# Conv attention: the key's tap products from ScalarE to GpSimd, and two VectorE operations in another form

### What is the reference?

```python
def _L1_attn_ref(x, Wq, bq, Wk, bk, Wv, bv, Wo, bo, conv_w, conv_b):
    Q, K, V = ...                                  # (b, h, s, dh), from the layer norm of x
    scores = jnp.einsum('bhqd,bhkd->bhqk', Q, K) / np.sqrt(dh)
    x = scores.transpose(0, 2, 1, 3).reshape(b * s, h, s)
    x = lax.conv_general_dilated(x, conv_w, window_strides=(1,), padding=[(1, 1)],
                                 dimension_numbers=('NCW', 'OIW', 'NCW'))
    x = x + conv_b[None, :, None]
    scores = x.reshape(b, s, h, s).transpose(0, 2, 1, 3)
    weights = jax.nn.softmax(scores, axis=-1)
    out = jnp.einsum('bhqk,bhkd->bqhd', weights, V).reshape(b, s, e)
    return out @ Wo.T + bo
```

### Which lines change?

The left and the right tap product of each key after the first go from ScalarE to GpSimd, each with a semaphore of its own. The two planes of `tap_of` now hold the left and the right product of one chunk, no longer one product of each of two chunks. ScalarE's two key copies of a head move from ahead of the high halves of units 2 and 5 to behind those of units 1 and 2. VectorE's product of the group's sum with the inverse, and the layer norm's apply for later batches, are written as `scalar_tensor_tensor` in place of `tensor_tensor` and `tensor_scalar`. Declarations and the counts at the end are cut from the diff.

```diff
@@ -2013,13 +2013,19 @@
                         g.wait_ge(key_low.sem, key_low.at(at - DC))
                         g.tensor_scalar(KC[:, ch, :], K[b % 2][:, ch, 1:S + 1], taps[:, ch, 3 * h + 1:3 * h + 2], 1.0,
                                         ALU.mult, ALU.mult).then_inc(tap_one.sem, 1)
+                        g.wait_ge(tap_two.sem, tap_two.at(seen - 1))
+                        g.tensor_scalar(tap_of[:, 0, :], K[b % 2][:, ch, 0:S], taps[:, ch, 3 * h:3 * h + 1], 1.0,
+                                        ALU.mult, ALU.mult).then_inc(tap_left.sem, 1)
+                        g.wait_ge(tap_three.sem, tap_three.at(at - 1))
+                        g.tensor_scalar(tap_of[:, 1, :], K[b % 2][:, ch, 2:S + 2], taps[:, ch, 3 * h + 2:3 * h + 3],
+                                        1.0, ALU.mult, ALU.mult).then_inc(tap_right.sem, 1)
                         g.wait_ge(tap_one.sem, tap_one.at(seen))
-                        g.wait_ge(tapped.sem, tapped.at(2 * seen - 1))
-                        g.tensor_tensor(KC[:, ch, :], KC[:, ch, :], tap_of[:, ch, :], ALU.add)\
+                        g.wait_ge(tap_left.sem, tap_left.at(seen))
+                        g.tensor_tensor(KC[:, ch, :], KC[:, ch, :], tap_of[:, 0, :], ALU.add)\
                             .then_inc(tap_two.sem, 1)
                         g.wait_ge(tap_two.sem, tap_two.at(seen))
-                        g.wait_ge(tapped.sem, tapped.at(2 * seen))
-                        g.tensor_tensor(KC[:, ch, :], KC[:, ch, :], tap_of[:, ch, :], ALU.add)\
+                        g.wait_ge(tap_right.sem, tap_right.at(seen))
+                        g.tensor_tensor(KC[:, ch, :], KC[:, ch, :], tap_of[:, 1, :], ALU.add)\
                             .then_inc(tap_three.sem, 1)
 
                 def low(hh):
@@ -2200,17 +2206,6 @@
             @block.scalar
             def _(a):
 
-                def tap(hh, ch, k):
-                    b, h = hh // H, hh % H
-                    if h == 0:
-                        a.wait_ge(k_ready.sem, k_ready.at(4 * b + 4))
-                    if k == 0:
-                        a.wait_ge(tap_three.sem, tap_three.at(DC * (hh - 1) + ch + 1))
-                    else:
-                        a.wait_ge(tap_two.sem, tap_two.at(DC * (hh - 1) + ch + 1))
-                    a.activation(tap_of[:, ch, :], K[b % 2][:, ch, k:S + k], ACT.Copy,
-                                 scale=taps[:, ch, 3 * h + k:3 * h + k + 1]).then_inc(tapped.sem, 1)
-
                 def high(hh, ch):
                     a.wait_ge(scored.sem, scored.at(TB * (hh - 1)))
                     a.wait_ge(tap_three.sem, tap_three.at(DC * hh + ch + 1))
@@ -2284,7 +2279,6 @@
                 high(0, 1)
                 for j in range(TB):
                     queries(0, j)
-                tap(1, 0, 0)
                 a.wait_ge(v_scaled.sem, v_scaled.at(5))
                 values_high(0, 0)
 
@@ -2300,18 +2294,12 @@
                         move_norm(b + 1, NORM_FILL[at], back_bank)
                     if b + 1 < B and at in K_FILL:
                         move_keys(b + 1, K_FILL[at], back_bank)
-                    if j == 0 and hh + 1 < H * B:
-                        tap(hh + 1, 0, 2)
-                    if j in (1, 3) and hh + 1 < H * B:
-                        tap(hh + 1, 1, j - 1)
-                    if j in (2, 5) and hh + 1 < H * B:
-                        high(hh + 1, j // 3)
-                    if j == 6 and hh + 2 < H * B:
-                        tap(hh + 2, 0, 0)
                     if u + 7 >= U and (u + 7) % U < TB and (u + 7) // U < B:
                         queries((u + 7) // U, (u + 7) % U)
                     if u < ALL:
                         high_probs(u)
+                    if j in (1, 2) and hh + 1 < H * B:
+                        high(hh + 1, j - 1)
                     if u == 4:
                         a.wait_ge(v_scaled.sem, v_scaled.at(7))
                         a.activation(wo[:], wo[:], ACT.Copy, scale=wo_scale[:, 0:1]).then_inc(wo_scaled.sem, 1)
@@ -2352,8 +2340,9 @@
                     v.reciprocal(inv_sum[:], sums[group % 4][:]).then_inc(inverted.sem, 1)
                     v.wait_ge(parts_added.sem, parts_added.at(group + 1))
                     v.wait_ge(inverted.sem, inverted.at(group + 1))
-                    v.tensor_tensor(mix[:, tile0:tile0 + 4, h * HD:(h + 1) * HD], group_sum[:],
-                                    inv_sum[:].to_broadcast([P, 4, HD]), ALU.mult).then_inc(normalized.sem, 1)
+                    v.scalar_tensor_tensor(mix[:, tile0:tile0 + 4, h * HD:(h + 1) * HD], group_sum[:], 1.0,
+                                           inv_sum[:].to_broadcast([P, 4, HD]), ALU.mult, ALU.mult)\
+                        .then_inc(normalized.sem, 1)
 
                 def move_queries(b, k, bank):
                     m, half = k // 2, k % 2
@@ -2421,8 +2410,9 @@
                 def apply(b, tile):
                     v.wait_ge(q_low.sem, q_low.at(TB * b))
                     v.wait_ge(n.rstd_ready.sem, n.rstd_ready.at(b + 1))
-                    v.tensor_scalar(n.xn[:, tile, :], X[:, TB * b + tile, :], n.mv[:, tile, 0:1],
-                                    n.rstd[:, tile:tile + 1], ALU.subtract, ALU.mult).then_inc(n.normed.sem, 1)
+                    v.scalar_tensor_tensor(n.xn[:, tile, :], X[:, TB * b + tile, :], n.mv[:, tile, 0:1],
+                                           n.rstd[:, tile:tile + 1].to_broadcast([P, D]), ALU.subtract, ALU.mult)\
+                        .then_inc(n.normed.sem, 1)
 
                 v.wait_ge(k_ready.sem, k_ready.at(4))
                 v.wait_ge(cleared.sem, cleared.at(4))
```

More of the change, by code:

```diff
@@ L1884, in stage_conv_attention @@
     biased = c("biased")
-    tapped = c("tapped")
+    tap_left, tap_right = c("tap_left"), c("tap_right")
     tap_one = c("tap_one")
@@ L2492, in stage_conv_attention @@
     first_taps.passed(2 * DC)
-    tapped.passed(2 * DC * (H * B - 1))
-    for k in (tap_one, tap_two):
+    for k in (tap_one, tap_left, tap_right, tap_two):
         k.passed(DC * (H * B - 1))
```

### What did one profiled run look like?

The page is one execution under the profiler, slowest core; times in us unless marked ns, Lnnn a source line. Parts: engine busy times, 40 slices in busy tenths (PEclk is TensorE's granted clock), DMA queues, the critical chain, the costliest instruction groups (busy, mean ns, idle before and its releaser), DMA issues. The chain is left out here.

```text
span 3875.0 us, 58774 instructions
## 1 busy us (share of the span) xinstructions
PE 3314.4 (86%) x18963; PEld 2568.7 (66%) x18963; DVE 2948.7 (76%) x5827; ACT 2590.8 (67%) x3859; POOL 1805.9 (47%) x1098
## 2 busy tenths in 40 slices
PE   6867724269999999999999999996888887799999
PEld 4645521146777777777777777774666566799999
DVE  4567889779888888888888989994878787474347
ACT  2334544458888988888888989993667676354443
POOL 0034410016656656565665656661767676260015
PEclk9989956589999999999999999997899898799999
DMA  1046800038888888887888889994559578542224
GB/s 51 0 87 126 152 23 1 1 111 143 151 148 152 153 148 151 147 155 141 157 147 149 157 145 161 163 163 78 95 101 179 105 130 155 171 159 89 75 84 146
DMA packets 1571485, 469.87 MB, mean 121 GB/s; under 512 B 1507318, under 2 KB 1565303, under 8 KB 1569911
## 3 DMA queue, kind: packets, MB, share of 16 engines
q1 hardware_dynamic: 1565047, 449.40, 60.8%
q0 software_dynamic: 6144, 16.79, 1.3%
HBM read 49.00 MB, written 39.58 MB: 23 GB/s over the span
## 5 line engine op out<-in xcount | busy, mean ns | idle before, releaser
L2331 DVE TENSOR_REDUCE d_neg_max<-psum 128x1 f32<-128x1024 f32 x512 | 624.6, 1220 | 161.7 <-PE psum L2066 160.7
L2066 PE MATMUL psum<-d_KH,d_QH 128*128 128x512 f32 x2048 | 685.0, 416 | 25.3 <-DVE d_halves L2340 20.7
L2222 ACT ACTIVATE psum<-psum,d_bias 128x1024 f32<-128x1024 f32 x512 | 558.2, 1090 | 214.7 <-DVE d_bias L2335 205.1
L2340 DVE SCALAR_TENSOR_TENSOR d_halves<-psum,d_halves 128x1024 f16<-128x1024 f32 x512 | 624.3, 1219 | 32.8 <-ACT d_halves L2229 28.2
L2066 PE MATMUL psum<-d_KL,d_QH 128*128 128x512 f32 x2048 | 638.5, 393 | 0.0
L2066 PE MATMUL psum<-d_KH,d_QL 128*128 128x512 f32 x2048 | 636.6, 392 | 0.0
L2022 POOL TENSOR_TENSOR d_KC<-d_KC,d_tap_of 128x1024 f32<-128x1024 f32 x126 | 302.2, 2398 | 536.9 <-ACT d_tap_of L2211 536.9
L2229 ACT ACTIVATE d_halves<-psum 128x1024 f16<-128x1024 f32 x512 | 521.7, 1019 | 3.5
L2066 PEld LDWEIGHTS psum<-d_KH,d_QH 128*128 128x128 f32 x2048 | 356.8, 188 | 172.7 <-issue 69.0
L2066 PEld LDWEIGHTS psum<-d_KL,d_QH 128*128 128x128 f32 x2048 | 385.0, 188 | 87.7
L2066 PEld LDWEIGHTS psum<-d_KH,d_QL 128*128 128x128 f32 x2048 | 385.0, 188 | 87.2
(11 more groups left out here) (542 smaller groups left out, 7479.9 us busy)
## 6 DMA issues: line engine op xcount, KB each, us to landing
f_weights_raw<-in_L_ffn_packed_dram SPq DMA_DIRECT2D x10, 1088.0 KB, 14.8
f_tile<-expert_rows SPq DMA_DIRECT2D x71, 128.0 KB, 2.1
f_expert_out<-f_tile SPq DMA_DIRECT2D x71, 128.0 KB, 1.7
d_probsT<-d_halves SPq DMA_TRANSPOSE x512, 4.3
f_tile<-kept_rows SPq DMA_DIRECT2D x64, 128.0 KB, 2.1
expert_rows<-d_group_mixT SPq DMA_DIRECT2D x7, 1024.0 KB, 11.4
residual_stream<-in_x_dram SPq DMA_DIRECT2D x4, 1024.0 KB, 9.7
kept_rows<-f_tile SPq DMA_DIRECT2D x32, 128.0 KB, 1.7
```

What stands on the lines that cost most here:

```text
L2066: last = t.matmul(scores_at(u)[:, cols], q_part[:, ch, j * P:(j + 1) * P], k_part[hh % 2][:, ch, cols], start=k == 0, stop=k == 5)
L2222: a.activation(scores_at(u), scores_at(u), ACT.Exp, bias=bias[u % 2][:, 0:1], accum_out=sums[u // 4 % 4][:, u % 4, :]).then_inc(probs_read ...
L2331: v.tensor_reduce(neg_max[u % 2][:], scores_at(u), AXIS.X, ALU.max, negate=True)\
L2340: v.scalar_tensor_tensor(halves[u % 4][:, 1, :], scores_at(u), LIFT, halves[u % 4][:, 0, :], ALU.mult, ALU.subtract).then_inc(probs_low.se ...
```

### What were the times without the change?

| | |
|---|---|
| time, median of 3 runs | 3880.29 us |
| the profiled execution's time | 3876.76 us |
| its span in the trace | 3875.0 us |
| busy over the span: PE, PEld | 3314.4, 2568.7 us |
| busy over the span: DVE, ACT, POOL | 2948.7, 2590.8, 1805.9 us |
| granted TensorE clock, mean | 0.929 |

### What did the forecast say?

The prediction took TensorE to bound the conv attention stage, with 37 us idle; 18 us back, most of the 20.7 us low-half wait and a little of the copies, gave 3862 us, range 3842 to 3886.

### What happened to the run time?

Slower: a run takes 0.82% more time than it did.

| | before | after |
|---|---|---|
| median of 6 runs | 3879.89 us | 3913.98 us |
| ratio of the runs, 95% interval | | 1.0082 (1.0067 to 1.0097) |
| the profiled execution, its span | 3876.76, 3875.0 us | 3912.06, 3910.3 us |
| conv attention, first maximum to last low half | 1773.5 us | 1816.1 us |
| gaps of TensorE in it | 40.2 us | 69.5 us |

One of the six runs after, of 11838.15 us at a mean granted clock of 0.273, is left out of the ratio; the median of the other five is 3912.06 us. The last three rows are summed from the two traces. All of the loss lies in the changed stage: it is 43 us longer, and the span 35 us, as the other stages together took some 7 us less in this execution.

The account below looks back on a forecast made before the run.

Parts of the forecast that it names:

- The stage is bound by TensorE, and at most its 37 us of idle time can be gained: Conv attention stage: TensorE busy 1737 of 1774 us, matmuls untouched; largest named idle part 20.7 us, awaiting VectorE's low halves.
- The new form should save VectorE some 25 us on the group's product: VectorE's group product, mean 456 ns over a median of 226 ns: rewriting it should save some 25 us.
- GpSimd has the room: GpSimd takes 251 products of 1140 ns, from 1072 to about 1360 of 1774 us; about 21.3 us work per 27.7 us head.
- The key copies leave the loop by moving behind the high halves of earlier units: ScalarE's key copies, now after the high halves, leave the loop scores, maximum, exponential, high half, low half, free buffer.
- ScalarE's relief shortens the loop, worth 18 us: ScalarE loses 251 tap products, 288 of 1556 us, three quarters between exponential and high half; 18 of TensorE's 37 us return.
- The strongest way to the other side: Extra products contend with VectorE at 2.4 us; GpSimd needs 26.4 us per head, late keys stall ScalarE; about 3945 us.

### Why was the prediction wrong?

It forecast 3862 us (3842 to 3886) and 0.69 for faster; the time was 3913.98 us, 0.8% slower than before.

**The main cause.** VectorE's operations whose tensors all lie in SBUF wait until the GpSimd instruction then running has ended, and after the change they meet one more often: of the 128 group products (the group's sum times the inverse of the softmax sum) 99 took over 0.3 us, in place of 53. The product went from a mean of 456 to 742 ns, and VectorE's low halves, which free the score buffers, came later: TensorE's wait for them rose from 20.7 to 45.5 us. With the inverse sums alone moved to PSUM, so that the product reads one operand from SBUF and one from PSUM, every product took 220 to 224 ns and the time fell from 3912.06 us, the median of the five runs in the ratio, to 3885.49 us, 1.0006 of the kernel before (0.9991 to 1.0020): some 27 of the 32 us lost. The same edit gave the kernel before only 7 us.

The Trainium skill, "SBUF — State Buffer", section "Who interferes with whom", says that a VectorE instruction with two SBUF inputs contends with a GpSimd instruction that reads SBUF, and that one with at most one such input does not, outside the modes that use both ports. The trace agrees on both sides: all 99 products of over 0.3 us end 0.07 to 0.09 us behind a GpSimd instruction, and the low halves, with one input in PSUM, keep 1.22 us beside GpSimd.

Point by point:

- *The stage is bound by TensorE, and at most its 37 us of idle time can be gained.* This held as a bound on the gain. No bound was set on the loss: the stage's gaps grew by 29 us (40.2 to 69.5), and behind the long ones the granted clock stood at 0.50 (1.2 GHz) for 34 us, where the stage before had none. At half speed that is, as an estimate, 17 us of work; the two come to 46 us beside the 43 us by which the stage is longer.
- *The new form should save VectorE some 25 us on the group's product.* This is the step that failed, and its sign: the product took 90.5 us of the stretch in place of 57.4, 33 us more where 25 us less were forecast. The rows showed a mean of 456 ns over a median of 226, and the prediction saw that some products wait, but took the form for the reason without looking at what ran beside them. In the trace before, all 53 products of over 0.3 us already ended within 0.09 us behind a GpSimd instruction. With the old forms put back the changed kernel took 3920.91 us, with a product of 782 ns: the form makes no difference.
- *GpSimd has the room.* In its own time it had: the products took 1.14 us, as forecast, it was busy 1349 of 1774 us (1360 forecast), and ScalarE never waited for a key. What was missed is that it matters when GpSimd works. Before, the first group product of a head came when GpSimd had ended an addition or had at most 0.15 us of it left (in all heads but one), and took 0.228 us; after the change it took 0.689. The amount of work isn't the measure: with the side products left out, GpSimd was as busy as before the change, and the kernel still took 3901.15 us, 0.5% more than before.
- *The key copies leave the loop by moving behind the high halves of earlier units.* They do, but GpSimd's subtraction for the key's low half follows them, and in its new place it runs when the first product of 62 of the 64 heads comes, with some 0.65 us left. The added long products lie here: 62 first products of a head took over 0.3 us in place of 1, and 37 second ones in place of 52. With the side products left out and the copies put one unit later, GpSimd was idle at each of these and the first product took 0.225 us in place of 0.674. How much of the 32 us the copies' place costs, and how much the side products, stays open: without the products the loss was 0.5% in place of 0.8%, and no run had the products with the copies in another place.
- *ScalarE's relief shortens the loop, worth 18 us.* By the program all of the tap products but the very first, and not three quarters, stood between an exponential and its high half, so there was more to relieve than the prediction counted. The high half did come sooner: from the end of the exponential to its start went from 0.84 to 0.18 us. But the low half stands behind the next unit's maximum in VectorE's program, so the time from the high half's end to the low half's end rose from 1.63 to 2.35 us, and from the maximum to the low half nothing changed (6.23 and 6.22 us). A small gain may lie beneath the loss: TensorE's wait for ScalarE's copies of the layer norm fell from 5.8 to 1.8 us. No run had the relief alone, so its worth stays open; with the product freed in both kernels, the changed one was 12 us behind (9 us by their ratios to the kernel before).
- *The strongest way to the other side.* Contention with VectorE was named, but with GpSimd as the one that waits (products of 2.4 us). It was VectorE that waited, and GpSimd kept its 1.14 us.

What stays open: how much of the remaining 9 to 12 us is owed to each of the three other groups that wait (the queries' and values' low halves and the apply, 75.3 against 38.6 us of VectorE), and why fewer but longer waits cost as much as many short ones. With the side products left out and the key copies one unit later, the product's sum fell from 102 to 60 us, but the time did not fall with it (3905.99 us beside 3901.15).

### What carries over to other kernels?

Before work is moved to GpSimd, list VectorE's operations whose tensor inputs are all in SBUF, small ones too, and see what GpSimd does when each is issued, also where another engine's move shifts GpSimd's old work: an operation of 0.2 us can take 2.3 us behind one of GpSimd's additions and hold up all that stands behind it in VectorE's program. A mean of twice the median is a sign of it, and the test is whether the long ones end together with an instruction of the other engine. Putting one of the two operands in PSUM took the wait away here; another form of the operation did not.

### What did the runs show of the hardware?

- A `scalar_tensor_tensor` with both tensors in SBUF waited for GpSimd as a `tensor_tensor` did (742 and 782 ns on average, where 224 ns is the shortest); with one tensor in PSUM it did not (220 to 224 ns). The apply as `tensor_scalar`, with one tensor operand, in SBUF, waited too (1024 ns on average, 398 ns the shortest).
- The waits ran one way where it mattered: GpSimd's products took 1139 to 1148 ns on average after the change and 1140 ns before. Where the group product came within 0.05 us behind the start of one of GpSimd's left products, it kept its 224 to 254 ns (ten times), and that GpSimd product took 1160 to 1184 ns over a median of 1124; issued 0.054 and 0.060 us behind such a start, it took 1137 and 1135 ns.
- In the changed kernel TensorE had ten gaps of 2.2 to 3.5 us between 890 and 2640 us, and behind eight of them the granted clock stood at 0.50 for 3.4 to 6.8 us, 34 us in all. In the kernel before the longest gap there was 1.7 us, and the clock stayed at 1.00. With the side products left out the longest gap was 1.9 us, and the clock stood at 0.50 for 17 us.
